# Attention keys in two parts, with the weighted sums as seven block products

## What was changed

- The 4096 keys of a sequence come in two parts of 2048, one after the other. For each part its values are projected (16 tiles, of which 8 by block products), and then all 16 pairs of query tiles pass over it. The score matmuls and those of the quantized layer stay as many.
- The weighted sum of a pair of query tiles over 2048 keys is a product of 256x2048 by 2048x1024, cut in 2x2 blocks, as seven block products of eight matmuls for eight. It needs sums of blocks of the values (four `TV` blocks, made once in each part) and of the transposed probabilities (R1 to R4, for every pair). VectorE makes R1 to R4 in the first part and GpSimd in the second. VectorE and ScalarE join the products in `O`.
- ScalarE takes the exponential twice for each tile and part: once for the row's sum, once more with the sum's logarithm in its bias, so that the probabilities are normalized. The first part's results go to DRAM in float32, are loaded again in the second part, scaled on ScalarE and added on GpSimd. The negated logarithm of the first part's sum is kept, and bounds the shift of the second part.
- The sequence is no longer resident as a whole: four blocks of keys stay, the others are stored to DRAM in bf16 and loaded for the second part. The projections' scratch shares its SBUF with the tiles of the attention.
- VectorE's last step of each normalization, and the first step of the quantization, move to ScalarE. The special code for the last three tiles of the program is gone.

```diff
-NPG = 32
+NP = 16
+KH = 2048
 NQP, NWG = 16, 6
+NPG = 48
+SEQ = ((4, 5, 6, 7, 0, 1, 2, 3), (0, 1, 2, 3, 4, 5, 6, 7))
...
+    xbh = scratch("xbh", [B * 4 * 128, 8 * TBW], BF16)
+    o1h = scratch("o1h", [B * S, D], F32)
...
+        P11, P12, P21, P22 = [PT[:, i] for i in range(4)]
+        R1, R2, R3, R4 = [PS[:, i] for i in range(4)]
+        O11, O12, O21, O22 = (O[:, 0, 0:TBW], O[:, 0, TBW:D], O[:, 1, 0:TBW],
+                              O[:, 1, TBW:D])
...
+        def ps_wait(e, E_, k):
+            if E_ // NP % 2 == 0:
+                e.wait_ge(ps_dv, 4 * (h0_pairs(E_) - 1) + k)
+            else:
+                e.wait_ge(ps_po, 4 * h1_index(E_) + k)
...
+            def scores(G, t):
+                ph, p = G // NP, G % NP
+                if t == 0:
+                    e.wait_ge(qt_ld[(G + 1) % 2], 16 * (G // 2 + 1))
+                    if p == 0:
+                        e.wait_ge(y_ac, 8 * (ph + 1))
+                        e.wait_ge(y_dv, 20 * (ph + 1))
+                for j in range(4):
+                    if p > 0 or t > 0:
+                        if j % 2 == 0:
+                            e.wait_ge(s_ev, 2 * (2 * G + t - 1) + j // 2 + 1)
+                        if t == 0 and j == 2 and p >= 2:
+                            e.wait_ge(o_dv, 5 * (G - 2) + 4)
+                    for c in range(8):
+                        mm = e.matmul(ps[:, j, :],
+                                      qtt[(G + 1) % 2][:, c, t * 128:(t + 1) * 128],
+                                      XC[j][:, c, :], start=(c == 0), stop=(c == 7))
+                    mm.then_inc(s_mm, 1)
...
             def attend(E_):
-                if E_ > 0:
-                    e.wait_ge(o_ev, E_ * 2)
-                for h in range(2):
-                    for q in range(4):
-                        if h == 0:
-                            e.wait_ge(pt_ld[q], 16 * (E_ + 1))
-                        for c in range(q * 8, q * 8 + 8):
-                            mm = e.matmul(ps[:, 4 + h, :], PT[:, c, :],
-                                          VP[:, c, h * TBW:(h + 1) * TBW],
-                                          start=(c == 0), stop=(c == NST - 1))
-                        mm.then_inc(pv_mm, 1)
...
+                ph = E_ // NP
+
+                def product(bank, left, right, start, stop):
                     for c in range(8):
+                        mm = e.matmul(ps[:, bank, :], left[:, c, :], right[:, c, :],
+                                      start=(start and c == 0), stop=(stop and c == 7),
+                                      skip_group_check=True)
+                    mm.then_inc(pv_mm, 1)
+
+                e.wait_ge(pt_ld[0], 16 * (E_ + 1))
+                e.wait_ge(o_ac, 2 * E_)
+                product(4, P11, V11, True, False)
+                ps_wait(e, E_, 2)
+                e.wait_ge(vt_dv, 4 * (ph + 1))
+                e.wait_ge(o_dv, 5 * E_)
+                product(5, R2, TV2, True, False)
+                last = E_ % NP == NP - 1
+                e.wait_ge(s_ev, 4 * (E_ + (1 if last else 2)))
+                product(2, R1, TV1, True, False)
+                e.wait_ge(pt_ld[1], 16 * (E_ + 1))
+                e.wait_ge(o_ac, 2 * E_ + 1)
+                product(4, P12, V21, False, True)
+                ps_wait(e, E_, 3)
+                e.wait_ge(o_dv, 5 * E_ + 1)
+                product(5, R3, TV3, False, False)
+                ps_wait(e, E_, 4)
+                e.wait_ge(o_dv, 5 * E_ + 2)
+                product(2, R4, V22, False, True)
+                e.wait_ge(o_dv, 5 * E_ + 3)
+                product(5, P22, TV4, False, True)
...
+                    G0 = ph * NP
+                    for G in range(G0, G0 + NP):
+                        scores(G, 0)
+                        if hf == 1 and G >= G0 + 3:
+                            ffn(G - 3, 0)
+                        scores(G, 1)
+                        if hf == 1 and G >= G0 + 3:
+                            ffn(G - 3, 1)
+                        if G > G0:
+                            attend(G - 1)
+                    L = G0 + NP - 1
+                    if hf == 0:
+                        attend(L)
+                        continue
...
+            def neg_max(G, t):
+                i, hf = 2 * (G % NP) + t, G // NP % 2
+                e.wait_ge(s_ev, 4 * G + 2 * t + 2)
+                step(e.tensor_reduce(out=col(smx(t, 2)), in_=col(smx(t, 0), 2),
                                      axis=AX, op=MAXO))
                 e.wait_ge(v_step, steps[0])
+                step(e.tensor_scalar(out=col(smx(t, 3)), in0=col(smx(t, 2)),
+                                     scalar1=col(rtc(i)), scalar2=None, op0=ADD))
                 e.wait_ge(v_step, steps[0])
+                if hf == 0:
+                    e.tensor_scalar(out=col(smx(t, 4)), in0=col(smx(t, 3)),
+                                    scalar1=col(rtc(i)), scalar2=-INV32, op0=SUB,
+                                    op1=MUL).then_inc(negm_dv, 1)
+                    return
+                step(e.tensor_scalar(out=col(smx(t, 3)), in0=col(smx(t, 3)),
+                                     scalar1=col(rtc(i)), scalar2=-INV32, op0=SUB,
+                                     op1=MUL))
+                e.wait_ge(v_step, steps[0])
+                e.tensor_scalar(out=col(smx(t, 4)), in0=col(smx(t, 3)),
+                                scalar1=col(nlc(i)), scalar2=None,
+                                op0=MINO).then_inc(negm_dv, 1)
...
+            def p_sums(E_):
+                for i in (3, 2, 0, 1):
+                    e.wait_ge(pt_ld[i], 16 * (E_ + 1))
+                e.tensor_tensor(out=R1, in0=P21, in1=P22, op=ADD).then_inc(ps_dv, 1)
+                ps_wait(e, E_, 1)
+                e.tensor_tensor(out=R2, in0=R1, in1=P11, op=SUB).then_inc(ps_dv, 1)
+                e.tensor_tensor(out=R3, in0=P11, in1=P21, op=SUB).then_inc(ps_dv, 1)
+                ps_wait(e, E_, 2)
+                e.tensor_tensor(out=R4, in0=P12, in1=R2, op=SUB).then_inc(ps_dv, 1)
+
+            def attend_out(E_, k):
+                if k == 0:
+                    e.wait_ge(pv_mm, 7 * E_ + 2)
+                    e.wait_ge(o_ac, 2 * E_ + 1)
+                    e.tensor_tensor(out=O12, in0=ps[:, 5, :], in1=O21,
+                                    op=ADD).then_inc(o_dv, 1)
+                elif k == 1:
+                    e.wait_ge(pv_mm, 7 * E_ + 3)
+                    e.tensor_tensor(out=O22, in0=ps[:, 2, :], in1=O21,
+                                    op=ADD).then_inc(o_dv, 1)
+                elif k == 2:
+                    e.wait_ge(pv_mm, 7 * E_ + 5)
+                    e.wait_ge(o_dv, 5 * E_ + 2)
+                    e.tensor_tensor(out=O22, in0=ps[:, 5, :], in1=O22,
+                                    op=ADD).then_inc(o_dv, 1)
+                elif k == 3:
+                    e.wait_ge(pv_mm, 7 * E_ + 6)
+                    e.tensor_tensor(out=O12, in0=ps[:, 2, :], in1=O12,
+                                    op=ADD).then_inc(o_dv, 1)
+                else:
+                    e.wait_ge(pv_mm, 7 * E_ + 7)
+                    e.tensor_tensor(out=O21, in0=ps[:, 5, :], in1=O21,
+                                    op=ADD).then_inc(o_dv, 1)
...
+                    for G in range(G0, G0 + NP):
+                        p = G - G0
+                        if hf == 0:
+                            if p >= 1:
+                                p_sums(G - 1)
+                            row_term(G, 0)
+                            scores_out(G, 0, 0)
+                            scores_out(G, 0, 1)
+                            neg_max(G, 0)
+                            if p == 0:
+                                vt_sums2(ph)
+                            row_term(G, 1)
+                            scores_out(G, 1, 0)
+                            scores_out(G, 1, 1)
+                            neg_max(G, 1)
+                            if p >= 1:
+                                for k in range(5):
+                                    attend_out(G - 1, k)
+                        else:
+                            scores_out(G, 0, 0)
+                            if p >= 2:
+                                norm1(G - 2, 0)
+                            scores_out(G, 0, 1)
+                            neg_max(G, 0)
+                            if p == 0:
+                                vt_sums2(ph)
+                            if p >= 2:
+                                a_scale(G - 2, 0)
+                            if p >= 3:
+                                ffn_out(G - 3, 0)
+                            scores_out(G, 1, 0)
+                            if p >= 2:
+                                norm1(G - 2, 1)
+                                quant(G - 2, 0)
+                            scores_out(G, 1, 1)
+                            neg_max(G, 1)
+                            if p >= 2:
+                                a_scale(G - 2, 1)
+                            if p >= 3:
```

(163 more changed lines are left out.)

1306 lines of the change are left out of this document (615 added, 691 removed).

## The program it belongs to

```python
def attn(x, W1, b1, W2, b2, W3, b3, W4, b4):        # x: 16 x 4096 x 1024
    Q, K, V = x @ W1 + b1, x @ W2 + b2, x @ W3 + b3
    scores = jnp.einsum('bse,bte->bst', Q, K) / math.sqrt(1024)
    out = jnp.einsum('bst,bte->bse', jax.nn.softmax(scores, axis=-1), V)
    return out @ W4 + b4

def ffn(x, weight):
    w_scale = jnp.mean(jnp.abs(weight)) + 1e-08
    w_quant = jnp.clip(jnp.round(weight / w_scale), -1.0, 1.0)
    a_scale = jnp.max(jnp.abs(x), axis=-1, keepdims=True) + 1e-08
    a_quant = jnp.round(jnp.clip(x / a_scale * 127.0, -128.0, 127.0))
    return jnp.einsum('bsi,oi->bso', a_quant, w_quant) * (w_scale * a_scale / 127.0)

x = layernorm(x + attn(x, ...))
x = layernorm(x + ffn(x, weight))
```

## The kernel as it stood

| what | value |
| --- | --- |
| time, median of 3 | 2512.22 us (2510.19 to 3018.06) |
| profiled execution: time of its slowest core (its span) | 2508.0 us |
| TensorE busy | 2467.7 us (98%), 11449 matmuls |
| VectorE busy | 1590.4 us (63%) |
| ScalarE busy | 500.0 us (20%) |
| GpSimd busy | 268.9 us (11%) |
| granted TensorE clock | 0.996 to 0.999 on all cores |
| chain that ended last | 96% TensorE |

### Profiler output for the unedited kernel

How to read it: one execution, slowest core, us unless ns; L and a number is a source line. 1 busy time by engine, 2 the same in 40 slices (tenths; PEclk the granted TensorE clock), 3 DMA queues, 4 the chain that set the end, 5 groups by cost and what they waited for, 6 DMA issues and landing times.

```text
span 2508.0 us, 34009 instructions; the slowest of 8 cores (2496.7 to 2508.0 us)
## 1 busy us (share of the span) xinstructions
PE 2467.7 (98%) x11449; PEld 1114.0 (44%) x11449; DVE 1590.4 (63%) x3130; ACT 500.0 (20%) x638; POOL 268.9 (11%) x226
## 2 busy tenths in 40 slices
PE   7999999999999999999999999999999999999998
PEld 3444444444444444444444444444444444444443
DVE  2647656666666666666657564666666666666666
ACT  1132111111111111111122212111111111111112
POOL 2000011111111111111100001111111111111110
PEclk9999999999999999999999999999999999999999
DMA  9962033333333333333586103333333333333332
GB/s 159 189 177 93 26 80 85 84 85 84 84 85 84 85 85 84 85 84 85 114 164 168 38 13 75 84 87 86 86 86 85 89 88 86 86 85 84 84 81 63
DMA packets 404153, 229.25 MB, mean 91 GB/s; under 512 B 342800, under 2 KB 377616, under 8 KB 403472
## 3 DMA queue, kind: packets, MB, share of 16 engines
q1 hardware_dynamic: 367376, 149.22, 26.2%
q0 software_dynamic: 36320, 75.51, 13.6%
q10 hardware_dynamic: 288, 2.36, 0.3%
HBM read 113.78 MB, written 54.53 MB: 67 GB/s over the span
## 4 chain that ended last, share of the span: by engine, by line
PE 96%; DVE 1%; DMA 1%; issue 0%; ACT 0%; POOL 0%; another core or an unknown queue 0%; DVEq 0%; ACTq 0%; SPq 0%; POOLq 0%
PE ps L423 35%; PE ps L397 35%; PE ps L410 8%; PE ps L334 6%; PE ps L246 6%; PE ps L319 2%; PE ps L229 1%; PE ps L472 1%; DMA w2s<-w2t 1%; PE ps L191 1%; DMA aqT<-aqb 0%; ACT Pb L1164 0%; PE ps L178 0%; DVE scor L768 0%
## 5 line engine op out<-in xcount | busy, mean ns | idle before, releaser
L397 PE MATMUL ps<-xT,qtt 128*128 128x512 bf16 x4096 | 904.1, 379 | 3.9 <-DVE VP L742 2.0
L423 PE MATMUL ps<-VP,PT 128*128 128x512 bf16 x4096 | 894.5, 379 | 1.1 <-DVE attn L890 1.1
L397 PEld LDWEIGHTS ps<-xT,qtt 128*128 128x128 bf16 x4096 | 399.9, 98 | 488.7 <-issue 5.7
L423 PEld LDWEIGHTS ps<-VP,PT 128*128 128x128 bf16 x4096 | 400.1, 98 | 485.3 <-issue 1.6
L768 DVE TENSOR_SCALAR_CACHE_REDUCE scor<-ps 128x1024 f32<-128x1024 f32 x256 | 312.6, 1222 | 278.6 <-PE ps L397 270.2
L1164 ACT ACTIVATE Pb<-scor,stats 128x4096 bf16<-128x4096 f32 x64 | 237.4, 3709 | 360.0 <-DVE stats L843 360.0
L410 PE MATMUL ps<-wqT,aqT 128*128 128x512 fp8e4 x992 | 227.1, 383 | 4.2 <-DMA aqT<-aqb 4.2
L890 DVE SCALAR_TENSOR_TENSOR attn<-ps,stats,r2b 128x512 f32<-128x512 f32 x128 | 96.1, 751 | 206.0 <-PE ps L423 190.0
L1146 ACT ACTIVATE stats<-stats,epsln 128x1 f32<-128x1 f32 x63 | 18.5, 294 | 1038.8 <-DVE stats L787 1038.8
L1286 POOL TENSOR_TENSOR r2b<-r2b,bob 128x1024 f32<-128x1024 f32 x64 | 149.9, 2343 | 431.5 <-DVE junk L777 431.5
L1307 POOL DMA_DIRECT2D r2b<-xt x64 | 36.9, 576 | 1444.8 <-DVE attn L890 1199.8
(11 more groups left out here) (165 smaller groups left out, 1623.6 us busy)
## 6 DMA issues: line engine op xcount, KB each, us to landing
r2b<-xt POOLq DMA_DIRECT2D x64, 512.0 KB, 4.1
out<-x SPq DMA_DIRECT2D x63, 512.0 KB, 3.0
xT<-xf POOLq DMA_DIRECT2D x16, 1024.0 KB, 25.8
qts<-VP SPq DMA_DIRECT2D x32, 512.0 KB, 5.2
qtt<-qts POOLq DMA_DIRECT2D x64, 256.0 KB, 4.4
wsa<-wt SPq DMA_DIRECT2D x8, 512.0 KB, 10.8
wst<-wt SPq DMA_DIRECT2D x8, 512.0 KB, 3.3
PT<-Pb SPq DMA_TRANSPOSE x256, 3.1
```

The lines of the kernel that those rows point to most:

```text
L397: mm = e.matmul(ps[:, j % 4, :], qtt[:, i % 2, c, :], xT[:, c, j * TBW:(j + 1) * TBW], start=(c == 0), stop=(c == 7))
L423: mm = e.matmul(ps[:, 4 + h, :], PT[:, c, :], VP[:, c, h * TBW:(h + 1) * TBW], start=(c == 0), stop=(c == NST - 1))
```

## Measured

The edit cost 18.7% of the run time.

The changed kernel takes 2981.14 us (median of 4 runs) where the kernel before takes 2511.9 us: ratio 1.187, 95% interval 1.184 to 1.189. It is 469 us slower, 409 us above the forecast of 2572 us and 321 us above the top of the range. In some executions of each kernel one die runs at a lower granted clock and ends later; ratios and gains here leave those executions out.

What follows compares the result with a forecast made beforehand. The prediction took TensorE, busy 98% of the span, to bound the kernel everywhere. It summed 2512 - 105 (TensorE work) + 60 (first part) + 70 (second part) + 35 (drains, refills, end) to about 2572 us, range 2480 to 2660.

Steps and rivals of the forecast that it cites:

- TensorE's work: Seven products for eight save TensorE 112 us, 16 more plain matmuls per batch cost 7 us: 105 us less work.
- First part: TensorE waits for VectorE's first eviction behind last transpose, four sums and row term: 1.9 us a pair, about 60 us.
- Second part: VectorE steps standing for GpSimd and the first product evicted behind a softmax cost 2.2 us a pair, 70 us.
- GpSimd and VectorE: In the second part, quantization and small softmax steps wait for GpSimd's additions, as one 1.04 us step did; within the 70 us.
- Drains, refills and the end: Two more drains and refills, and a last pair whose end is no longer cut in halves, cost 35 us.
- The strongest other side: Transposes land early and VectorE keeps pace in the second part; only 35 and some 25 us come back: 2467 us.

## Afterwards

### Why the prediction was wrong

The main cause of the outcome: the change lets TensorE do 107 us less work and then makes it wait, because the in-order programs of the other engines take turns in the wrong order around few buffers. On the slowest core TensorE stands idle 385 us more than before and its matmuls are 195 us slower; on core 1, which had no long stretch at a granted clock of 0.81, the two are 408 and 127 us. Four changes of order were made, with all the work kept. ScalarE scales the reloaded first result later in its round, and evicts a pair's first product ahead of a softmax. GpSimd issues the reload behind its additions. In the first part VectorE evicts scores ahead of the block sums. That kernel takes 2711 us where the changed kernel takes 2981 us, so order is shown for 265 of the 469 us (ratio 1.187 to 1.081). It is still 139 us above the forecast of 2572 us, and that remainder is only located, not explained.

- **TensorE's work.** Predicted: 105 us fewer. The count came out at 10954 matmuls for 11449, 107 us at the old rate. Right.
- **First part.** Predicted: the last transpose lands, four sums, the row term, then the first eviction, 1.9 us of waiting a pair, 60 us in all. The trace shows this sequence step for step, with regular waits of 2.0 to 3.0 us in the first sequence. The sum itself was off: its terms (3.1, four times 0.65, 1.3 and 1.22) make 8.2 us and not the 8.9 it gave, so by its own rows the wait was 1.1 us a pair. Measured, from the products' end to the next matmul, it is 9.9 us, mostly because VectorE could begin its sums only 4.35 us after the products and not 3.1. That 1.9 us came near is in part luck. TensorE's waits for this eviction add up to 77 us (44.8 and 32.5 us), 23 us of that in two long waits near the start of the two stages (10.1 and 13.1 us). With the eviction put ahead of the sums the kernel gained 114 us (96 us by the median of cores 0 to 3), well over the 60 us predicted. The mechanism was right, the term too small: it priced the wait alone, and the matmuls behind it were slower too (8.75 us for 7.07 in some rounds). On core 1 the gain of 109 us is 81 us of idle time and 28 us of faster matmuls.
- **Second part.** Predicted: 2.2 us a pair, 70 us, a figure that no sum stood behind, from steps of VectorE that stand for GpSimd and from a product evicted behind a softmax. Measured on the slowest core: 364 us lost, 11 us a pair, slower matmuls included. This is the step that failed. Both named effects are there (a quantization step takes 1724 ns on average instead of 694 ns; 140.9 us of waits for that eviction), but each was priced as if alone. What was missed is the round that they lie in: the first part's result can be reloaded only when the output three pairs back has been stored, ScalarE has that reload first in its round, and the next store is issued only behind what ends the round, ScalarE's last normalization and the transposes in the sync queue. ScalarE stood 350 us for the reload. With the scaling moved later, the product evicted before the softmax and the reload issued behind GpSimd's additions, 174 us came back. In the kernel with all four changes 220 us of this part's loss remain (1270 us for 1050 us of work).
- **GpSimd and VectorE.** Predicted from one step of 1.04 us in the trace of before: quantization and the small steps of the softmax would stand for GpSimd. Quantization did, the small steps did not (155 to 214 ns on average, as before). With GpSimd's additions cut to one column (most of those sums left out) the changed kernel gained 129 us, but only 33 us once the order was changed. With the scaling moved later and every addition kept, the quantization step took 808 ns on average instead of 1724, so what the additions cost hangs on when they meet it. The Trainium skill, page "SBUF — State Buffer", section "SBUF: two separate sides", calls the port pair that the two engines share an exclusive lock, held for a whole instruction, not a split of bandwidth. By that rule the trace agrees: 37 of the 64 steps take 0.69 to 0.79 us and the other 27 take 2.57 to 3.39 us, about an addition of 2.4 us longer, with none between.
- **The clock.** The sum had no term for it, since it stood at 0.996 or more before. It fell to 0.91 to 0.94, 195 us of busy time on the slowest core and 127 us on core 1. The difference goes with stretches at 0.81 that the slowest core had and core 1 had not; nothing here shows what caused those. Waits are shown as one cause of the rest: with two of them filled by matmuls that nobody reads, the clock rose to 0.96, the eight matmuls behind the longer wait took 1.89 us for 3.57, core 1 had 50 us less busy time on the same work, and the kernel took 47 us less.
- **Drains, refills and the end.** Predicted 35 us. Projections and values alone take 57 us longer (561 us for 504), 7 us of that the 32 more plain matmuls. Somewhat too small.
- **The strongest other side.** Predicted 2467 us if VectorE kept pace in the second part. VectorE was busy for 62% of it (428.5 of 695 us), 26.8 us a pair where 27 was estimated; room on an engine was not what was missing.

With all four changes of order the kernel is still 8% slower than before. Its TensorE idles 294 us against 40, and its matmuls are 53 us slower than at the old rate. By stage, projections and values take 55 us more than before and the attention 145 us more. The largest waits left are for VectorE's evictions of products (86 us) and at the joints between stages. Whether those can go without another buffer was not tried.

### What to carry to other kernels

When a change takes work off the engine that bounds the kernel, add up not only the other engines' busy time but each round: follow one buffer from its load to its store and back to the next load, through the order in which every engine does its work, and compare that length with the bounding engine's time for a round. In an in-order program, put evictions that TensorE waits for ahead of work that waits itself, and a reload's consumer as late as its own consumers allow. Price a regular wait of TensorE with the slow matmuls behind it: on core 1 the eviction moved forward in the first part gave back 81 us of idle time and 28 us of matmul time. Where two engines hold each other up, ask when their steps meet: moving one step of ScalarE took most of the stretching away, with no addition removed.

### What the runs showed of the hardware

- The granted clock behind a wait. After 5.4 us idle in the second part TensorE was granted half speed, its level of 1.2 GHz: eight matmuls took 3.57 us instead of 1.89. After waits of 2.0 to 3.0 us in the first part the next 32 took 8.75 us in some rounds and 7.07 in others.
- A level between. In the first part of the second sequence two cores of one die ran at a granted clock of 0.81, between 1.2 and 2.4 GHz, with 0.26 us a matmul, while the other cores of the chip had 0.90 to 1.00 in the same stretch (columns: stretch, its length, then busy time and instructions of TensorE, its weight loads, VectorE, ScalarE and GpSimd, granted clock, DMA share, GB/s):

```profile
1755.00:1785.00 30.00, 28.76 (x120) 12.28 (x118) 13.63 (x28) 10.26 (x12) 1.68 (x3) 0.90 0.48 122
1755.00:1785.00 30.00, 27.85 (x122) 12.16 (x121) 14.85 (x30) 10.26 (x12) 1.88 (x3) 0.94 0.48 123
1755.00:1785.00 30.00, 29.22 (x111) 12.07 (x112) 14.05 (x28) 10.27 (x12) 1.98 (x3) 0.81 0.45 118
1755.00:1785.00 30.00, 29.30 (x113) 11.98 (x112) 14.01 (x28) 10.27 (x12) 1.97 (x3) 0.81 0.46 119
```

These are cores 4 to 7 of the changed kernel. Cores 6 and 7 stood at this level about from 1740 to 1900, 2050 to 2190 and 2330 to 2470 us. Cores 4 and 5 had it in the first sequence, about from 320 to 470 us (core 4: 0.81 from 400 to 440 us). The Trainium skill, page "TensorE: Matmul & The Clock Gate", section "Seeing it yourself", tells of such a third level at 13/16 (81.2%), for a whole die at once. The number agrees; the extent does not, since in this stretch cores 4 and 5 of the same die had 0.90 and 0.94. With all four changes of order all eight cores had 0.98 or 0.99 in that stage. What brings the level on is not shown here.
- GpSimd adds 1024 bf16 columns in 2.12 us and 1024 float32 columns in 2.35 to 2.45 us: half the bytes save it a tenth. VectorE took 0.69 us for the same bf16 sums.
